# The opening of a four-layer kernel: demodulation sums in two PSUM banks with one square root, the first convolution issued ahead of that root, and VectorE's edge columns issued ahead of half of the weight splits and of the projections' low parts

### What is the reference?

```python
TYPES = ('same', 'upsample', 'same', 'downsample')
def _layer(x, style, w, b, mw, mb, typ):
    s = style @ mw.T + mb
    weight = SCALE * w * s[:, None, :, None]
    demod = lax.rsqrt(jnp.sum(weight * weight, axis=(2, 3)) + EPS)
    weight = weight * demod[:, :, None, None]
    ...            # conv (same / transposed + blur / same / blur + strided) + bias
def cond(x, style, weights, biases, mod_w, mod_b):
    out = x
    for i, typ in enumerate(TYPES):
        out = _layer(out, style, weights[i], biases[i], mod_w[i], mod_b[i], typ)
    return out
x = x + attn(cond(x, cond_512, ...), wq, bq, wk, bk, wv, bv)   # q = h @ wq.T + bq, ...
x = x + ffn(cond2(x, ...)); x = x + latent_attn(cond(x, ...)); x = x + sign_ffn(cond2(x, ...))
```

### Which lines change?

The demodulation sums of the four quadrants of partitions went to eight banks, two for each quadrant (banks 0 to 7); now all quadrants write to banks 4 and 5, and one activation over 128 partitions takes the root. TensorE no longer waits for the root before C1, which writes banks 0 to 3. VectorE's splits become two calls, `cu2` ahead of WA and `cw4` with the sums after EA, and the three low parts of the projections come after both constant steps.

```diff
@@ prepare_tensor
-                mm = nc.tensor.matmul(k.ps[rows, 2 * q + c // 2, to:to + count],
+                mm = nc.tensor.matmul(k.ps[rows, 4 + c // 2, to:to + count],
                                       p.demsq[rows, c * LAYERS + l, :],
                                       p.stysq[rows, c, at:at + count], start=True, stop=True)
@@ prepare_scalar
-    for q in range(GB):
-        rows = slice(q * S, (q + 1) * S)
-        nc.scalar.activation(p.dem[rows, :, :].rearrange("p (a c) n -> p a (c n)", a=2),
-                             k.ps[rows, 2 * q:2 * q + 2, 0:2 * DEM_COLS], ACT.Sqrt,
-                             bias=p.eps[rows, :], scale=CONV_SCALE ** 2).then_inc(k.dem_root, 1)
+    nc.scalar.activation(p.dem[:, :, :].rearrange("p (a c) n -> p a (c n)", a=2),
+                         k.ps[:, 4:6, 0:2 * DEM_COLS], ACT.Sqrt, bias=p.eps[:, :],
+                         scale=CONV_SCALE ** 2).then_inc(k.dem_root, 1)
@@ prepare_split, prepare_sums
-def prepare_split(dve, nc, k, p):
-    v = nc.vector
+def prepare_split(dve, nc, k, p, j):
     dve.wait_ge(k.mix_ready, MIXES)
+    out, mix = ((k.cu2, p.mixT), (k.cw4, k.cv4))[j]
     for q in range(GB):
         rows = slice(q * S, (q + 1) * S)
-        for out, mix in ((k.cu2, p.mixT), (k.cw4, k.cv4)):
-            v.tensor_copy(out[rows, :, :, :], mix[rows, :, q % 2:6:2, :]).then_inc(k.split_ready, 1)
+        nc.vector.tensor_copy(out[rows, :, :, :], mix[rows, :, q % 2:6:2, :]).then_inc(k.split_ready, 1)
+
+def prepare_sums(dve, nc, k, p):
+    v = nc.vector
     v.tensor_tensor(p.sums[:, :, :, :], p.raw[:, :, 2:4, 0, :], p.raw[:, :, 2:4, 1, :], ALU.add
                     ).then_inc(k.sums_ready, 1)
@@ prepare_table
-    dve.wait_ge(k.dem_root, GB)
+    dve.wait_ge(k.dem_root, 1)
@@ tensor_program
     prepare_tensor(pe, nc, k, k.prep)
-    pe.wait_ge(k.dem_root, GB)
     pe.wait_ge(k.ident_ready, 2)
     pe.wait_ge(k.edges_zero, EDGES)
     conv_tensor(pe, nc, k, "C1", 0)
@@
     conv_tensor(pe, nc, k, "EA", 0)
-    pe.wait_ge(k.split_ready, SPLITS)
+    pe.wait_ge(k.split_ready, GB)
     conv_tensor(pe, nc, k, "WB", 0)
     pe.wait_ge(k.cw3_ready, 3 * GB)
     conv_tensor(pe, nc, k, "EB", 0)
+    pe.wait_ge(k.split_ready, SPLITS)
     conv_tensor(pe, nc, k, "EC", 0)
@@ vector_program
     conv_vector(dve, nc, k, "C1", 0, 2)
-    prepare_split(dve, nc, k, k.prep)
-    for slot, j in (("WA", 0), ("EA", None), ("EB", 1), ("EC", None)):
-        conv_vector(dve, nc, k, slot, 0, 2)
-        if j is not None:
-            attention_weights_low(dve, nc, k, k.attn, j)
+    prepare_split(dve, nc, k, k.prep, 0)
+    conv_vector(dve, nc, k, "WA", 0, 2)
+    conv_vector(dve, nc, k, "EA", 0, 2)
+    prepare_split(dve, nc, k, k.prep, 1)
+    prepare_sums(dve, nc, k, k.prep)
+    conv_vector(dve, nc, k, "EB", 0, 2)
+    conv_vector(dve, nc, k, "EC", 0, 2)
     const_vector(dve, nc, k, 0, 0)
     const_vector(dve, nc, k, 0, 1)
-    attention_weights_low(dve, nc, k, k.attn, 2)
+    for j in range(3):
+        attention_weights_low(dve, nc, k, k.attn, j)
     dve.wait_ge(k.const_steps, 4)
```

### Where does the old version spend its time?

How to read it: one execution, slowest core, us unless ns; L and a number is a source line. 1 busy time by engine, 2 the same in 40 slices (tenths; PEclk the granted TensorE clock), 3 DMA queues, 4 the chain that set the end, 5 groups by cost and what they waited for, 6 DMA issues and landing times.

```text
span 2462.2 us, 92259 instructions
## 1 busy us (share of the span) xinstructions
PE 2311.8 (94%) x42096; PEld 1734.0 (70%) x42096; DVE 1529.6 (62%) x3088; ACT 815.6 (33%) x1703; POOL 169.2 (7%) x210
## 2 busy tenths in 40 slices
PE   5999999999699999799999999999999999999998
PEld 3666666666466666678878878787888787676766
DVE  5667666777556556466767676667667676433332
ACT  2344444443232232223332232333333322333333
POOL 1011110111112111000000000000000000000000
PEclk8999999999799999999999999999999999999999
DMA  4111211111243443131322232322313223222211
GB/s 142 31 47 52 79 33 50 51 50 55 85 137 127 154 143 109 39 104 63 104 87 88 87 101 74 99 68 86 105 62 104 87 87 100 74 83 70 79 52 53
DMA packets 103909, 203.30 MB, mean 83 GB/s; under 512 B 7393, under 2 KB 10977, under 8 KB 103265
## 3 DMA queue, kind: packets, MB, share of 16 engines
q1 hardware_dynamic: 103520, 197.39, 24.7%
HBM read 159.62 MB, written 37.75 MB: 80 GB/s over the span
## 4 chain that ended last, share of the span: by engine, by line
PE 78%; DVE 12%; issue 5%; ACT 3%; DMA 1%; SPq 0%; POOL 0%; DVEq 0%; ACTq 0%; POOLq 0%
PE ps L617 13%; PE ps L1708 13%; PE ps L391 9%; PE ps L1644 9%; PE ps L1005 8%; PE ps L304 4%; PE ps L1658 4%; PE ps L1018 4%; PE ps L405 2%; PE ps L336 2%; PE ps L1034 2%; PE ps L1059 2%; PE ps L1693 1%; PE ps L1988 1%; PE ps L320 1%
## 5 line engine op out<-in xcount | busy, mean ns | idle before, releaser
L1644 PE MATMUL ps<-qaT,wq 128*128 128x256 f32 x2560 | 335.4, 284 | 21.7 <-DVE qf L1815 10.7
L1644 PEld LDWEIGHTS ps<-qaT,wq 128*128 128x128 f32 x2560 | 312.4, 189 | 54.1 <-issue 23.1
L1708 PE MATMUL ps<-wvo,oT 128*128 128x512 f32 x1024 | 268.4, 402 | 1.1 <-ACT oT L1795 1.1
L391 PE MATMUL ps<-x,wm 32*32 32x508 f32 x7168 | 255.8, 598 | 2.7 <-issue 1.0
L1708 PEld LDWEIGHTS ps<-wvo,oT 128*128 128x128 f32 x1024 | 185.3, 190 | 43.8 <-issue 9.5
L1005 PE MATMUL ps<-wqkv_parts,yTs 128*128 128x512 f32 x768 | 200.7, 411 | 5.0 <-DVE v_ctxh L1170 4.5
L1815 DVE TENSOR_TENSOR qf<-ps,rope_turned 128x512 f32<-128x512 f32 x256 | 163.0, 678 | 44.2 <-PE ps L1644 44.2
L391 PEld LDWEIGHTS ps<-x,wm 32*32 32x32 f32 x7168 | 108.6, 103 | 102.9 <-issue 79.5
L1005 PEld LDWEIGHTS ps<-wqkv_parts,yTs 128*128 128x128 f32 x768 | 144.1, 194 | 47.8 <-issue 14.9
L1801 ACT ACTIVATE scores<-scores,rms 128x256 f32<-128x256 f32 x128 | 58.1, 501 | 319.3 <-DVE scores L1843 319.1
L617 PE MATMUL ps<-w_parts,yTs 128*128 128x138 f32 (+1 forms) x768 | 148.8, 347 | 4.0 <-DVE yTs L535 2.8
(11 more groups left out here) (231 smaller groups left out, 3639.2 us busy)
## 6 DMA issues: line engine op xcount, KB each, us to landing
wvo_low<-wvo_low SPq DMA_DIRECT2D x64, 1024.0 KB, 5.6
x_after<-xres SPq DMA_DIRECT2D x96, 256.0 KB
xin<-x_after SPq DMA_DIRECT2D x24, 1024.0 KB, 5.9
xres<-x_after SPq DMA_DIRECT2D x96, 256.0 KB
xin<-x SPq DMA_DIRECT2D x8, 1024.0 KB, 10.5
xres<-x SPq DMA_DIRECT2D x32, 256.0 KB
latent_stage<-w_o SPq DMA_DIRECT2D x8, 1024.0 KB, 5.5
out<-xres SPq DMA_DIRECT2D x32, 256.0 KB
```

The source lines that it names most:

```text
L391: mm = nc.tensor.matmul(k.pc[b * S:(b + 1) * S, g, EDGE:D - EDGE], k.wm[rows, b, near, :], k.x2[rows, b, at:at + IN], start=near == 0, sto ...
L1644: mm = nc.tensor.matmul(k.pb[:, 2 + kind, j * T2:(j + 1) * T2], lhsT, rhs, start=m == 0, stop=m == len(factors) - 1)
L1708: mm = nc.tensor.matmul(k.pb[:, g, :], l.oT[:, int(kind == 1), g, hp, :], l.wvl[:, hp, :] if kind == 2 else l.wvo[:, 4 * c + hp, :], start ...
```

### What were the times without the change?

| what | value |
|---|---|
| median of three runs | 2462.79 us (2458.5 to 2466.09) |
| profiled execution | 2464.24 us, span 2462.2 us |
| TensorE busy | 2311.8 us, 94% of the span |
| VectorE busy | 1529.6 us, 62% |
| ScalarE busy | 815.6 us, 33% |
| chain that ended last | TensorE 78%, VectorE 12%, issue 5%, ScalarE 3% |
| TensorE busy in the first of 40 slices (61.6 us each) | five tenths, granted clock eight tenths |

### What did the forecast say?

The kernel was taken as TensorE-bound, busy 94% of the span, with any shortening of the opening moving the rest forward. Terms 4 + 5.3 + 1, about 10.3 us, perhaps 1 more from the clock; predicted 2452 us, range 2446 to 2458.

### What happened to the run time?

Run time stayed within half a per cent, down by 0.36%.

Measured side by side, 20 runs each, the changed kernel takes 2453.94 us (median, 2449.21 to 2459.22) and the kernel before 2460.68 us (2456.71 to 2467.84). The ratio is 0.9964 with a 95% interval of 0.9955 to 0.9973: 8.9 us less (6.6 to 11.1, the ratio applied to 2460.68). The difference of the two medians alone is 6.7 us. The profiled execution of the changed kernel has a span of 2450.1 us, 12.1 less than the one before; single executions scatter by some 5 us to either side, so the opening is read from the timelines and the whole from the ratio.

A forecast was written before the change was run, and what follows sets the result against it.

The forecast's parts named there:

- VectorE's order: Before WB: half of the splits, the sums and a low part leave TensorE's 7.35 us wait, 5.3 us.
- C1 no longer behind four roots: Opening: C1 starts at about 19.5 us instead of 24.31 if x has landed, its emptying moving along; 3.5 to 4.8 us.
- What left the path: VectorE's work ahead of WB: half of the splits and the sums, some 3 us, and one low part, 2.28 us.
- Constants: Constant steps between WB and Y: no longer delayed by the later low part, worth another 1 us.
- Low parts under Y: During Y: the three low parts, 6.8 us, now lie where VectorE was idle.
- The clock: TensorE between 40 and 50 us, granted 0.50: shorter waits may keep it higher, worth perhaps 1 us.
- The way that was named to the other side: First projections: the clock's drop falls there, costing as much as was won and more, 2466 us; slower had chance 0.03.

### Why was the prediction right in its sum and wrong in one of its terms?

The main cause: the opening, one chain through all engines in which TensorE waits, got 10.06 us shorter, and the first projection starts at 51.85 us for 61.91. C1, the first convolution, no longer stands behind four square roots, and VectorE reads what TensorE waits for (the results of WA and EA, ahead of WB, the second step of the merged kernel) before half of its weight splits, the sums and the low parts of the projection matrices. The whole time fell by 8.9 us by the ratio (6.6 to 11.1), by 6.7 between the medians, so the 10.06 us arrive at the end within what the measurement can tell. The forecast was 10.3 us from the waits, a time of 2452 us in a range of 2446 to 2458; measured were 2453.94. That the sum of the waits came so near is in part luck, as two terms missed in opposite directions: at Y, the merged convolution, 4.98 us came from C1 where the sum had 4, 3.96 from VectorE's order where it had 5.3, and 1.08 from the stretch between WB and Y where it had 1.

- **C1 no longer behind four roots: forecast 3.5 to 4.8 us.** The step held for the start of C1, 4.48 us earlier (19.83 us, forecast about 19.5). Its emptying came 4.98 us earlier, as C1's matmuls took 588 ns instead of 1055 and it was emptied 5.18 us behind its start instead of 5.68. With this half of the change alone the kernel took 2457.39 us for 2462.66, ratio 0.9979 (0.9962 to 0.9996), and Y began 4.81 us earlier. With the wait for the single root put back into the changed kernel, C1 began 1.42 us later: so 3.06 us of the start come from one root of 0.90 us in place of four in 3.65, and 1.42 from not waiting for it. Beyond that x's landing is the bound, or in two of the executions GpSimd's scaled weights; in one execution x came so late that C1 waited for it until 21.01 us.
- **VectorE's order: forecast 5.3 us before WB, of which TensorE's WA and EA would hide perhaps nothing.** This term was mis-sized. It gave 3.96 us (WB 8.94 us earlier, less the 4.98 of C1). From the start of WA, the first step of the merged kernel, to WB's there were 9.43 us before, 5.47 in the changed kernel and 4.00 to 4.01 in three runs with the new order where WA ran at the full clock. What VectorE was relieved of is thus 5.43 us, as forecast; but in the trace of the changed kernel WA took 2.87 us for 1.56, and VectorE waited 1.83 us for TensorE, so 1.47 us were hidden where nothing was forecast. While VectorE had work of its own there, as with the C1 half alone, the same slow WA of 2.87 us cost nothing (9.42 us). Once the longer branch is cut, the next one shows. With the new order alone, behind four roots, the kernel took 2456.74 us for 2462.66, ratio 0.9978 (0.9962 to 0.9994). At Y's start the two halves alone gave 4.81 and 7.11 us, together 10.02; 0.57 of the 7.11 came from C1, which was done sooner there with nothing changed ahead of it.
- **What left the path.** Moving one low part of 2.28 us back between WA and EA made that distance 6.20 us, 2.20 more: priced rightly. Putting all splits and sums back ahead of WA made it 7.49, 3.49 more. The splits and sums were under-priced at some 3 us, because four of the splits lie beside a multiplication on GpSimd there and take 2.74 us instead of 1.49.
- **Constants: forecast 1 us.** The wait held: TensorE's wait between the two constant steps is 0.71 us for 1.75. From WB to Y are 7.63 us for 8.71, 1.08 less, but this distance depends on WB's own time too: in two runs that have the same order there (the wait for the root put back, two matmuls added) WB took 4.63 and 4.83 us for 4.09 in the changed kernel, and from WB to Y were 8.71 and 8.93 us, although the wait between the steps was 0.61.
- **Low parts under Y: held.** Three in 6.68 us, from 39.65 on, beside Y of 9.02 us.
- **The clock: forecast perhaps 1 us of gain from shorter waits.** It gave on one side and took on the other. C1 gained the 0.50 us above and WA lost 1.47 us on the path; Y, still partly at the half level, gained nothing (from its start to the first projection are 12.11 us before and 12.07 after). The way that was named to the other side, a drop on the fully busy first projections that costs more than was won, did not come: the first group of them took 5.82 us in both kernels, and where Y ran longer at the half level it took 9.64 to 10.21 us instead of 9.02 to 9.06, at most 1.2 us. The Trainium skill, in "TensorE: Matmul & The Clock Gate", Part 1, says that the default state is throttled and that activity releases the throttle; the traces agree so far that C1's matmuls take 1055 ns after a wait of 5.10 us and 588 ns in the changed kernel after 0.90 us, but the same start gave 1054 ns in another run.

What stays open: which executions have C1 and WA at the full clock. In seven of the eight traces one of the two had it and the other did not: with C1's matmuls at 1052 to 1055 ns at the median (five traces) WA took 1.56 us, and with 588 ns (two traces) 2.87 us. The eighth lies between, with 609 ns and 1.66 us. The fast C1 is the worse of the two here: from C1's start to WB's are 12.32 us in the changed kernel, and 10.93 to 11.78 in the three traces with the new order and a slow C1. One trace for each kernel can't tell how often either comes, and the run with two added matmuls, meant to hold the clock, differed already ahead of them.

The profiled spans differ by 12.1 us where the medians differ by 6.7. The opening is 10.07 us of that, the lead when the first store of x_after is issued, at 99.59 us; the rest arose later. With VectorE's order alone the lead was 6.31 us at that store and 2.88 at the last one. What moves the later stretches from one execution to the next no run here shows.

### What carries over to other kernels?

In an opening where one engine waits for a chain through the others, put on each in-order engine first what the chain needs and last what only a later stage needs: here a few calls moved on VectorE, one wait lifted on TensorE and one root for four were worth 10 us of 62. After cutting one branch, price the one beside it at the half clock of TensorE too, since short matmuls between waits can run at it: WA took 2.87 us in two of eight traces and 1.56 in five. And join small operations over fewer partitions into one over all: four roots over 32 partitions took 3.65 us, one over 128 took 0.90.

### What did the runs show of the hardware beyond that?

**The column of the granted clock can't be trusted in the opening.** The table by stretch has 1.00 from the start on and for all of C1, and in the list by tile of the kernel before C1's matmuls take 1055 ns at the median:

```profile
24.00:28.00 4.00, 3.69 (x66) 1.43 (x68) 2.73 (x11) 3.03 (x13) 0.78 (x1) 1.00 0.99 364
```

```profile
L304 PE MATMUL ps<-xin,w1s x96: 588/1055/1058, 24.3 to 29.2; 32*32 32x512 f32 x96
```

In the changed kernel they take 588 ns under the same 1.00, so in the opening the durations tell the clock and that column does not. Later it agrees with them: 0.50 over the slow WA of the changed kernel.

**VectorE's copies stretch beside GpSimd.** The timeline before, with GpSimd's rows among them:

```profile
31.70 0.35 DVE L849 COPY cw<-cv 32x384 f32<-32x384 f32 x1
32.07 0.82 POOL L548 TENSOR_TENSOR w1s<-cw,table 128x384 f32<-128x384 f32 x1
32.08 1.03 DVE L849 COPY cu<-mix_turned 32x384 f32<-32x384 f32 x1
33.03 0.34 DVE L849 COPY cw<-cv 32x384 f32<-32x384 f32 x1
33.36 1.47 POOL L554 TENSOR_TENSOR wv<-cv,table 128x768 f32<-128x768 f32 x1 [0.47 <-PE ps L320]
33.41 1.63 DVE L849 COPY cu<-mix_turned 32x384 f32<-32x384 f32 x1
```

A copy of 0.34 us that starts just behind a GpSimd multiplication ends only after it: 1.03 and 1.63 us. The Trainium skill, in "SBUF — State Buffer", Who interferes with whom, calls this an exclusive lock on a port pair that the two engines share; these rows agree, with VectorE as the one that is held up, by 0.7 and 1.3 us. So the second group of splits, moved to where GpSimd was idle, got 1.25 us cheaper by its place alone (2.74 to 1.49).
